# The skip term D*u written into PSUM by ScalarE instead of by a diagonal matmul

## The diff under test

ScalarE writes D*u for both halves of a pass into `yps` with two Copy activations that scale by D per channel (`seed_y`, once per pass, at nine slots of its own). It waits until VectorE has gated both halves of the pass before. TensorE's sum waits for both writes and has only the selector matmuls left, which add to what is in the bank. Two matmuls of zeros at the start of TensorE's program open the bank once; GpSimd sets the zeros. The diagonal matrices and VectorE's four instructions that made them are gone.

```diff
--- before.py
+++ after.py
@@ -153,6 +153,7 @@
                189, 189, 189, 189, 189, 189, 189, 248, 248, 248, 253, 253, 298, 298, 299, 299, 325, 325, 349, 349,
                364, 364, 364, 364, 395, 395, 410, 410, 425, 427, 433, 433, 433, 433, 433, 433, 433, 433, 433, 433,
                433, 433, 433, 433, 433, 433, 433, 433),
+    "seed_y": (20, 79, 134, 202, 275, 326, 393, 459, 523),
     "sum_half": (25, 54, 109, 130, 184, 192, 224, 266, 282, 315, 362, 390, 419, 453, 473, 508, 533, 627),
     "gate_y": (65, 74, 113, 129, 186, 197, 232, 270, 314, 321, 370, 388, 444, 454, 493, 518, 581, 626),
     "gate_stats": (-125, -46, 161, 217, 424, 477),
@@ -325,7 +326,7 @@
         wconv = flat[:, 0:2048].rearrange("p (a k e) -> p a k e", a=2 * HV, k=DC)
         taps = flat[:, 2048:4096].rearrange("p (a k e) -> p a k e", a=2 * HV, k=DC)
         inp = flat[:, 4096:4608].rearrange("p (a e) -> p a e", a=2 * HV)
-        ddiag = sb("ddiag", [P, 2 * HV, P])
+        zeros = sb("zeros", [P, L])
 
         u = sb("u", [P, 2, HV, TOK])
         bcrep = sb("bcrep", [P, 2, 2, NM, L])
@@ -373,8 +374,8 @@
         in_taps1, in_ctx0, in_ctx1 = sem("in_taps1"), sem("in_ctx0"), sem("in_ctx1")
         in_w = [sem(f"in_{n}") for n in ("w1", "w3", "w2")]
         half_made, sigm_step = sem("half_made"), sem("sigm_step")
-        zeroed, wconv_made, a_exp, a_made, diag_made = (sem(n) for n in (
-            "zeroed", "wconv_made", "a_exp", "a_made", "diag_made"))
+        zeroed, wconv_made, a_exp, a_made = (sem(n) for n in ("zeroed", "wconv_made", "a_exp", "a_made"))
+        zeros_set, y_opened, y_seeded = sem("zeros_set"), sem("y_opened"), sem("y_seeded")
         bank_full = [sem(f"bank_full{i}") for i in range(7)]
         bank_read = [sem(f"bank_read{i}") for i in range(7)]
         mag_ready, exp_ready, ln_ready, more_ready = (sem(n) for n in (
@@ -631,15 +632,10 @@
                                           start=True, stop=True), ("project_dt", i, h))
 
             def sum_half(p, h):
-                lay, b = ORDER[p]
-                n = 2 * p + h
-                if n == 0:
-                    pe.wait_ge(diag_made, 1)
-                if n >= 1:
+                n, k = HV * p + h, step_of(p)
+                pe.wait_ge(y_seeded, HV * (p + 1))
+                if h:
                     pe.wait_ge(y_gated, n)
-                at, k = L * b + begin(p), step_of(p)
-                nc.tensor.matmul(yps[:, h, 0:k], ddiag[:, lay * HV + h, :], u[:, lay, h, at:at + k],
-                                 start=True, stop=False, skip_group_check=True)
                 wait_c(pe, NG * (n + 1) - 1)
                 for m in range(NM):
                     for g in range(NG):
@@ -728,6 +724,11 @@
                     last = nc.tensor.matmul(ps[:, 0:DX], hidt[t][:, k, :], w2[:, k, :], start=(k == 0), stop=(k == NK - 1))
                 done(last, ("down", p, t))
 
+            pe.wait_ge(zeros_set, 1)
+            for h in range(HV):
+                last = nc.tensor.matmul(yps[:, h, :], zeros[:, 0:P], zeros[:], start=(h == 0), stop=(h == HV - 1),
+                                        skip_group_check=True)
+            last.then_inc(y_opened, 1)
             for slot in SLOTS:
                 for kind, p, *at in AT.get(slot, []):
                     if kind == "sum_half":
@@ -845,6 +846,18 @@
                 if part == 1:
                     ins.then_inc(decayed, 1)
 
+            def seed_y(p):
+                lay, b = ORDER[p]
+                at, k = L * b + begin(p), step_of(p)
+                act.wait_ge(y_opened, 1)
+                act.wait_ge(in_par, 16)
+                if p:
+                    act.wait_ge(y_gated, HV * p)
+                for h in range(HV):
+                    wait_read(act, ("conv", unit_of(p), h))
+                    nc.scalar.activation(yps[:, h, 0:k], u[:, lay, h, at:at + k], ACT.Copy, scale=chan[:, lay, h, 2:3])\
+                        .then_inc(y_seeded, 1)
+
             def gate_silu(q):
                 act.wait_ge(shift_ready[0], q + 1)
                 for i, p in enumerate(GATES[q]):
@@ -939,6 +952,8 @@
                         dt_ln(p)
                     elif kind == "dt_more" and p > 0:
                         dt_more(p)
+                    elif kind == "seed_y":
+                        seed_y(p)
                     elif kind == "gate_silu":
                         gate_silu(p)
                     elif kind == "ffn_norm":
@@ -1114,9 +1129,6 @@
                 nc.vector.tensor_scalar(chanh[:], chan[:, :, :, 0], 0.5, None, ALU.mult).then_inc(half_made, 1)
 
             def constants():
-                for a in range(2 * HV):
-                    ins = nc.vector.tensor_scalar(ddiag[:, a, :], idn, chan[:, a // HV, a % HV, 2:3], None, ALU.mult)
-                ins.then_inc(diag_made, 1)
                 scale_taps(1)
 
             nc.vector.memset(ctxt[:, :, 0:DC - 1], 0.0).then_inc(zeroed, 1)
@@ -1203,6 +1215,7 @@
                 nc.gpsimd.tensor_tensor(shift[which][:, 0:n], nmean[which][:, 0:n], rstd[which][:, 0:n], ALU.mult)\
                     .then_inc(shift_ready[which], 1)
 
+            nc.gpsimd.memset(zeros[:], 0.0).then_inc(zeros_set, 1)
             nc.gpsimd.memset(half[:], -0.5).then_inc(half_set, 1)
             nc.gpsimd.memset(minus[:], -1.0).then_inc(half_set, 1)
             for slot in SLOTS:
```

## What the kernel has to compute

```python
def step(state, xs):
    d_t, B_t, C_t, u_t = xs
    dA = jnp.exp(d_t[..., None] * A)
    state = state * dA + (d_t * u_t)[..., None] * B_t[:, None, :]
    y_t = jnp.einsum('ben,bn->be', state, C_t)
    return (state, y_t)
...
y = y + D[None, :, None] * u
y = y * jax.nn.silu(z)
...
x = x + ssm_0(ctx, layernorm(x));  x = x + ffn(layernorm(x))
x = x + ssm_1(ctx, layernorm(x));  x = x + moe(layernorm(x))
```

## Where the time went without the edit

| | |
|---|---|
| time, median of 3 runs | 375.26 us (374.81 to 376.79) |
| the profiled execution | 375.06 us, span 373.3 us |
| TensorE matmuls busy | 323.1 us (87%) |
| VectorE busy | 298.6 us (80%) |
| GpSimd busy | 276.5 us (74%) |
| ScalarE busy | 252.4 us (68%) |
| mean granted TensorE clock | 0.959 |

### Its profile

One profiled execution on the slowest core, in us unless ns is written; L12 is line 12 of the kernel. 1 busy time (PEld: TensorE's weight loads), 2 busy tenths in 40 slices (PEclk: granted clock), 3 DMA queues, 4 the chain that ended last, 5 costly groups with the idle time before them and its releaser, 6 DMA issues.

```text
span 373.3 us, 5594 instructions
## 1 busy us (share of the span) xinstructions
PE 323.1 (87%) x1732; PEld 222.0 (59%) x1732; DVE 298.6 (80%) x424; ACT 252.4 (68%) x538; POOL 276.5 (74%) x197
## 2 busy tenths in 40 slices
PE   2839698559879989989879998999999999999896
PEld 1614233247667557545645656788777766776665
DVE  1274978998999999989989769899898889894140
ACT  2599897876845899886747976574667595652341
POOL 0129998999899999799968999997999746230201
PEclk9987989759999999999999999899999999999999
DMA  7279637953864422036334520735130023000000
GB/s 243 99 188 272 246 81 177 343 223 94 193 122 113 112 55 67 2 80 149 109 83 99 119 49 1 160 75 106 29 80 8 16 49 105 3 15 16 0 16 15
DMA packets 33438, 37.44 MB, mean 100 GB/s; under 512 B 3288, under 2 KB 31896, under 8 KB 32640
## 3 DMA queue, kind: packets, MB, share of 16 engines
q1 hardware_dynamic: 33120, 36.81, 37.8%
q10 hardware_dynamic: 288, 0.26, 0.2%
HBM read 18.97 MB, written 1.31 MB: 54 GB/s over the span
## 4 chain that ended last, share of the span: by engine, by line
PE 39%; DVE 6%; ACT 4%; issue 4%; POOL 1%; POOLq 0%; ACTq 0%; DVEq 0%
PE gen L697 12%; PE gen L692 8%; PE gen L728 5%; PE gen L717 4%; PE yps L646 3%; PE hp L697 2%; PE hp L728 1%; DVE ring L974 1%; ACT hp L843 1%; PE gen L708 1%; DVE ring L981 1%; DVE hp L974 1%; PE gen L676 1%; ACT xn L865 1%; PE yps L641 1%
## 5 line engine op out<-in xcount | busy, mean ns | idle before, releaser
L1172 POOL TENSOR_TENSOR ring<-spread,bcrep 128x1024 f32<-128x1024 f32 (+2 forms) x72 | 151.5, 2121 | 6.0 <-DMA spread<-val 5.5
L843 ACT ACTIVATE hp<-spread,par 128x256 f32<-128x256 f32 (+2 forms) x288 | 115.0, 444 | 24.9 <-DVE ring L981 16.7
L974 DVE TENSOR_TENSOR_SCAN hp<-hp,ring 128x1024 f32<-128x1024 f32 (+2 forms) x51 | 99.8, 1956 | 3.5 <-POOL ring L1172 3.1
L697 PE MATMUL gen<-w,xnt 128*128 128x352 f32 x224 | 71.9, 466 | 5.3 <-DVE th L1041 2.4
L1192 POOL TENSOR_TENSOR hid<-th,upc 128x352 f32<-128x352 f32 (+1 forms) x25 | 26.5, 1062 | 53.3 <-ACT upc L905 20.5
L697 PEld LDWEIGHTS gen<-w,xnt 128*128 128x128 f32 x224 | 40.7, 190 | 29.2 <-ACT upc L905 3.8
L974 DVE TENSOR_TENSOR_SCAN ring<-hp,ring 128x1024 f32<-128x1024 f32 x21 | 47.9, 2283 | 8.5 <-ACT hp L843 6.4
L981 DVE TENSOR_TENSOR ring<-hp,bcrep 128x1024 f32<-128x1024 f32 (+1 forms) x51 | 53.6, 1050 | 0.7
L1185 POOL TENSOR_TENSOR ring<-ring,bcrep 128x1024 f32<-128x1024 f32 x21 | 49.4, 2361 | 1.6 <-DVE ring L974 1.6
L890 ACT ACTIVATE th<-gen 128x352 f32<-128x352 f32 (+1 forms) x42 | 21.3, 509 | 24.4 <-PE gen L697 16.3
L609 PE MATMUL gen<-ctxt,hid 128*128 128x512 f32 (+1 forms) x64 | 30.2, 634 | 7.3 <-DVE hid L1108 7.3
(11 more groups left out here) (118 smaller groups left out, 416.8 us busy)
## 6 DMA issues: line engine op xcount, KB each, us to landing
spread<-val SPq DMA_DIRECT2D x112, 128.0 KB, 2.4
bcrep<-bc_rows SPq DMA_DIRECT2D x32, 256.0 KB, 6.5
w<-w_t SPq DMA_DIRECT2D x3, 1408.0 KB, 8.9
spread<-val SPq DMA_DIRECT2D x32, 64.0 KB, 2.0
xs<-x SPq DMA_DIRECT2D x2, 512.0 KB, 7.8
wg<-w_gate_t SPq DMA_DIRECT2D x1, 1024.0 KB, 5.2
wu<-w_up_t SPq DMA_DIRECT2D x1, 1024.0 KB, 7.0
wd<-w_down_t SPq DMA_DIRECT2D x1, 1024.0 KB, 9.0
```

The source lines that it names most:

```text
L697: last = nc.tensor.matmul(ps[:, 0:EC], tokens(p)[:, k, i * P:(i + 1) * P], w[:, k, EC * c:EC * (c + 1)], start=(k == 0), stop=(k == KX - 1))
L843: ins = nc.scalar.activation(states(hp[k % 2][:], p, n)[:, m, :], spread[:, g, 0, h, 0:n], ACT.Exp, scale=aneg[:, a:a + 1])
L974: nc.vector.tensor_tensor_scan(by_b if c_on_pool(k) else tile, tile, by_b, 0.0, ALU.mult, ALU.add)\
L1172: ins = nc.gpsimd.tensor_tensor(to, spread[:, g, 1, h, 0:n].unsqueeze(1).to_broadcast([P, NM, n]), rows_bc(p, 0), ALU.mult)
```

## Forecast, written ahead of the run

VectorE was taken to bound 80 to 160 us and TensorE 240 to 280 us. 375.3 - 2.6 saved + 0.6 taken back + 0.3 for ScalarE = 373.6, less for weight loads: 373.3 us, range 370.5 to 376.3.

## Measured

Run time went down by 0.53%.

The changed kernel took 373.02 us (median of 20 runs, 371.94 to 375.17) against 375.28 us (20 runs, 372.71 to 376.79): ratio 0.9947, 95% interval 0.9932 to 0.9961, or 2.3 us. Measured a second time it took 373.23 us against 375.09 us, ratio 0.9962 (0.9937 to 0.9988). So the profiles are compared stretch by stretch.

What follows compares the result with a forecast made beforehand.

Steps and rivals of the forecast that it cites:

- Only pieces after about 200 us can count: Diagonal matmuls on the chain: of 6.9 us of TensorE's work, only the part after about 200 us saves time.
- TensorE's 3 us to spare between 80 and 160 us: From 80 to 160 us VectorE is busy 39 of every 40 us and TensorE has over 3 us to spare.
- seven matmuls on the chain after 200 us, 2.6 us: Late chain: five diagonal matmuls at 0.43 us and two at 0.22 us go, 2.6 us, of which 2 us is kept.
- 0.6 us taken back: After 200 us: part of the saving lost where the next step waits for VectorE or ScalarE rather than TensorE.
- ScalarE's new work, priced at 8.0 us and 0.3 us of it paid: 18 activations between decays: 14 of 467 ns, 4 of 362 ns; mostly hidden, the first pair perhaps partly paid before 60 us.
- The rival, five passes that each delay a scan by 0.93 us (377.3 us): Where VectorE is full, activation pairs delay its scans: 4.6 us lost against 2.6 gained; slower by over 0.5% had 0.18.
- The last 0.3 us of my sum, for weight loads that go too: Weight loads that go with the diagonal matmuls: lowers the sum from 373.6 to 373.3 us.
- The two matmuls that open the bank: Start of TensorE's program: the two opening matmuls run while TensorE waits for inputs.

## Review

### Why the prediction was right, and where it was not

I forecast 373.3 us, with 370.5 to 376.3; measured were 373.02 and, again, 373.23 us, against 375.28 and 375.09. The direction, the size and the cause in the large hold. The place was half wrong, and that the size came out so near is in part luck, as two misses nearly cancel.

**The main cause is TensorE's time.** The diagonal matmuls were 6.9 us of TensorE's work. With one matmul of the same size and no effect on the result put back ahead of each sum over the states, on top of ScalarE's writes, the kernel took 374.60 us, so by the medians 1.4 to 1.6 us of the gain went. Executions of one kernel fall into groups by their mean granted clock, and within a group the matmul undoes the whole gain: at 0.963 the medians are 374.01 us before, 372.23 changed and 374.14 with the matmul back; at 0.959 they are 375.17, 374.30 and 375.36. These groups are of 4 to 58 executions, and at 0.963 they are good to about 1 us. Three such matmuls ahead of each of the last ten sums (passes 4 to 8) gave 377.19 us, ahead of the four sums of passes 0 and 1 374.29 us, and of passes 2 and 3 375.64 us.

**"Only pieces after about 200 us can count": this step failed.** It came from TensorE's 3 us to spare between 80 and 160 us. With ScalarE's writes in passes 0 to 3 alone the kernel took 373.88 us, 1.3 us gained (interval 0.4 to 2.1), and 0.8 us at the mean clock 0.963 (373.24 against 374.01); with them in the later passes alone 374.55 us, 0.6 us gained (0 to 1.5). Busy shares of a stretch say that an engine has room on average, not that each of its waits has. Where in the early passes one matmul costs its time is left open: VectorE's scans from 90 to 190 us keep a fixed distance, to 0.1 us, in the profiles of every kernel with one such matmul or none, so it would have to be ahead of that, where they vary by more than 1 us from one execution to the next.

**The late part was counted too high: seven matmuls on the chain after 200 us, 2.6 us, less 0.6 us taken back.** Two profiles whose scans agree to 0.1 us from 88 to 190 us, the change and the change with the matmul put back, end 1.0 us apart (371.1 and 372.1 us). So 1.6 us is taken back, not 0.6. The two are level at 268 us, where a scan starts at 268.33 us in the change and at 268.30 with the matmul back, so between them the first three of the seven matmuls (at 211.5, 237.4 and 250.6 us before, 1.3 us in my sum) are worth nothing. What is gained comes behind: from that scan to VectorE's last one it is 63.7 to 63.8 us in the six profiles without matmuls ahead of the late sums and 64.35 to 64.6 us in the four with one. As to the matmul at 211.5 us, even three matmuls ahead of each of the two sums at 190 and 212 us, 2.6 us of work, left the scan at 227.7 us where it was (227.77 to 227.74). GpSimd was busy 39.64 of 40 us from 200 to 240 us, a row that I did not weigh. VectorE's 128x2 instruction `ve`, a step of the normalisation, waits out GpSimd's 2.36 us instruction there and takes 2.09 us, or 0.77 when it comes later. At 258 us it takes 2.28 to 2.35 us in all six profiles without late matmuls and 0.46 or 0.47 us in the five with them. The Trainium skill (SBUF — State Buffer, "Who interferes with whom") has the mechanism: VectorE and GpSimd share a pair of ports under an exclusive lock, which a tensor_scalar can take in its two-port modes, and whoever comes second waits for the whole instruction. The trace agrees in each of the five profiles looked at: `ve` ends within 0.05 us of GpSimd's instruction (227.67 and 227.65 us before, 229.33 and 229.31 after).

The two misses nearly cancel: I kept 2.0 us from the late part; in place of that stand 1.0 us there and 0.8 us early, 1.8 us at the mean clock 0.963 (0.9 us at 0.959). The rest of the 2.3 us lies in the mix of clocks (13 of 32 executions at 0.963 against 17 of 81) and in the spread. I had no term for this mix. In one set of runs it differed from kernel to kernel: 3 of 35 executions of the kernel before were at 0.963, but 6 of 12 with ScalarE's writes in passes 0 to 3 alone and 8 of 12 with the matmul put back, while in another the change had 5 of 12 and the kernel before 9 of 23. What moves it stays open.

**ScalarE's new work, priced at 8.0 us and 0.3 us of it paid:** the work was 7.4 us and the price nothing that can be measured. With both the matmuls and ScalarE's writes left out the kernel took 373.85 us (ratio 0.9932 to 0.9976, against 0.9947 and 0.9962 for the change), and at equal clock the same as the change: 372.28 against 372.23 and 374.38 against 374.30. The rival, five passes that each delay a scan by 0.93 us (377.3 us), did not come: the writes waited 0.8 us in all, and VectorE's scans between 90 and 190 us keep their distance with and without them. The last 0.3 us of my sum, for weight loads that go too, has nothing behind it: no run measured it. The two matmuls that open the bank ran at 1.1 us, as forecast ahead of the first inputs (first other matmul at 8.2 us).

### What to carry to other kernels

When the chain names an engine, look in the same stretch for a second one at 99% before counting the saving: here GpSimd, busy 39.64 of 40 us from 200 to 240 us, took back the first pieces, and the chain after the change moved from TensorE to VectorE. A busy time can hold a wait: VectorE's 39.75 of 40 us from 240 to 280 us had 1.9 us of waiting for GpSimd in it. To price a small instruction on a crowded engine, put it back three times in one place at a time, with no effect on the result; 1 us lies in the spread of executions, 4 us does not. Compare executions of equal mean clock, and take profiles that run alike up to the point in question.

### What was not expected of the hardware

- One kernel's executions fall into groups by mean granted clock: for the kernel before 374.01 us at 0.963 (17) and 375.17 us at 0.959 (58). Two profiles with nearly the same TensorE work and idle times ahead of 233 us (the kernel before and the one with the matmul put back; 1.25 and 1.22 us of idle before the transposes at 232 us) differ in that one falls to 1.2 GHz at 233.9 us for 3.4 us and the other does not; filling that idle time changed nothing (375.33 us).
- A two-column instruction of VectorE is recorded with 0.17 to 1.63 us in the profile before and with 2.35 us in the profile after (258.81 us), where it comes just behind the start of a 2.36 us instruction of GpSimd (258.77 us). It ends with that instruction, so most of its busy time reads as a wait.
- The first 16 matmul records of the program take 5.96 us before (7.33 to 13.3 us) and 6.63 us after (from 8.23 us), and the next 16 of the same shape 3.72 us in both, with the granted clock shown as 1.00 throughout. The start costs some executions over 1 us: the first scan begins at 32.80 us before, 33.96 after, and 32.26 to 34.40 us over all profiles.
